# Moving the low halves of the ffn weights from VectorE to GpSimd, and their zero test to ScalarE, in a two-block kernel

### What is the reference?

```python
# block 1, "attn": h1, h2 and fm are MLPs 128 -> 512 -> 128 with gelu
n  = ln(x, ln_g, ln_b)
W1 = mlp(n, h1_w1, h1_b1, h1_w2, h1_b2)
W2 = mlp(n, h2_w1, h2_b1, h2_w2, h2_b2)
W3 = tril(einsum('bzn,bsn->bzs', W1, W2))
t  = ln(gelu(einsum('bzs,bsm->bzm', W3, n)), ln_g, ln_b)
out = x + mlp(ln(x + t, ln_g, ln_b), fm_w1, fm_b1, fm_w2, fm_b2)

# block 2, "ffn": the weights hold -1, 0 and 1 only; tlin(x, w, s) = (x @ w.T) * s
h = silu(tlin(x, w1_w, w1_s)) * tlin(x, w2_w, w2_s)      # gate, 128 -> 512
h = gelu(tlin(h, h1_w, h1_s))                            # layer "a", 512 -> 512
h = gelu(tlin(h, h2_w, h2_s))                            # layer "b", 512 -> 512
return tlin(h, w3_w, w3_s)                               # w3, 512 -> 128
```

### Which lines change?

VectorE's `ffn_w_lo`, one operation per piece, goes. GpSimd makes the low halves in eleven blocks of 512 columns instead (`lo_block`), and its 22 additions into `lo_acc` go. ScalarE reads each finished piece of low halves once, takes absolute values and sums them per partition (`lo_sum`); what it writes besides the sum goes into the piece's place in `raw`. The flag is made from the six sums, the last reduction over `lo_acc` goes, and the loads of pieces 3 to 5 and `y_norm(0)` wait for the sums instead of the low halves. The lists of all engines and `TURNS` are ordered anew; apart from the operations named they hold the same steps.

```diff
+    F_BLOCKS = [(i, c, at + c - c0) for i, (c0, c1, at) in enumerate(F_PIECES) for c in range(c0, c1, DI)]
...
@@ sync
             for i in (3, 4, 5):
-                sp.wait_ge(*ffn_lo.at(0, i - 3))
+                sp.wait_ge(*lo_summed.at(0, i - 3))
                 ffn_piece(i)
...
@@ gpsimd
-            def lo_add(i):
-                c0, c1, _ = F_PIECES[i]
-                pool.wait_ge(*ffn_lo.at(0, i))
-                for w in range(c0, c1, 2 * P):
-                    piece, n = Fw[1][:, w:w + 2 * P].bitcast(f32), lo_added.count
-                    if n:
-                        pool.wait_ge(*lo_added.at(0, n - 1))
-                    nc.gpsimd.tensor_tensor(lo_acc[:, :], lo_acc[:, :] if n else piece, piece, ALU.add).then_inc(*lo_added.done(0, n))
+            def lo_block(n):
+                i, c0, at = F_BLOCKS[n]
+                pool.wait_ge(*ffn_hi.at(0, i))
+                nc.gpsimd.tensor_tensor(Fw[1][:, c0:c0 + DI], raw[:, at:at + DI], Fw[0][:, c0:c0 + DI].bitcast(f32),
+                                        ALU.subtract).then_inc(*ffn_lo.done(0, n))
...
@@ scalar
+            def lo_sum(i):
+
+                c0, c1, at = F_PIECES[i]
+                act.wait_ge(*ffn_lo.at(0, max(n for n, block in enumerate(F_BLOCKS) if block[0] == i)))
+                nc.scalar.activation(raw[:, at:at + c1 - c0], Fw[1][:, c0:c1].bitcast(f32), ACT.Abs,
+                                     accum_out=lo_sums[:, i:i + 1]).then_inc(*lo_summed.done(0, i))
...
@@ vector
-            def ffn_w_lo(i):
-
-                c0, c1, at = F_PIECES[i]
-                dve.wait_ge(*ffn_hi.at(0, i))
-                nc.vector.tensor_tensor_reduce(Fw[1][:, c0:c1], raw[:, at:at + c1 - c0], Fw[0][:, c0:c1].bitcast(f32), 1.0, 0.0,
-                                               ALU.subtract, ALU.max, lo_ends[:, i:i + 1]).then_inc(*ffn_lo.done(0, i))
...
             def lo_test():
-                dve.wait_ge(*ffn_lo.at(0, FP - 1))
-                dve.wait_ge(*lo_added.at(0, lo_added.per - 1))
-                nc.vector.tensor_reduce(lo_ends[:, FP:FP + 1], lo_acc[:, :], mybir.AxisListType.X, ALU.add).then_inc(*lo_reduced.done(0))
-                dve.wait_ge(*lo_reduced.at(0))
-                nc.vector.tensor_scalar(lo_any[:, :], lo_ends[:, :], 0.0, None, ALU.not_equal).then_inc(*lo_tested.done(0))
+                dve.wait_ge(*lo_summed.at(0, FP - 1))
+                nc.vector.tensor_scalar(lo_any[:, :], lo_sums[:, :], 0.0, None, ALU.not_equal).then_inc(*lo_tested.done(0))
...
```

More of the change, by code:

```diff
@@ L423, in _ @@
[L423 to L426, removed]
@@ L429, in _ @@
+            o_shift_(6); xr_b(7); t_r(7); f_r(4); y_r(6); x1_r(7); o_r(7); o_shift_(7); y_r(7); x_shift(); x_end(4); f_r(5)
+            x_end(5); f_r(6); x_end(6); last_rstd(0); last_rstd(1)
         @block.scalar
@@ L584, in _ @@
[L584 to L588, removed]
@@ new lines, in _ @@
+            up_act("h2", 0, 1); ffn_w_hi(2); up_act("h1", 2, 1); n_high(1); t_act(0); ffn_w_hi(3); up_hi("h1", 3, 1)
+            up_hi("h2", 1, 1); lo_sum(1); up_act("h1", 3, 1); up_act("h2", 1, 1); up_hi("h2", 2, 1); nT_high(2)
+            up_act("h2", 2, 1); down_hi("h1", 1); up_hi("h2", 3, 1); up_hi("h1", 0, 2); up_act("h2", 3, 1); ffn_w_hi(4)
+            up_hi("h1", 1, 2); up_act("h1", 0, 2); down_hi("h2", 1); up_act("h1", 1, 2); lo_sum(2); up_hi("h2", 0, 2)
+            up_hi("h1", 2, 2); up_act("h2", 0, 2); up_act("h1", 2, 2); score_hi(0, 1); up_hi("h1", 3, 2); mT_high(0)
@@ new lines, in _ @@
+            gate_hi(1, 0); fm_evict(1); gate_tanh(3, 0); gate_hi(2, 0); up_hi("h1", 0, 4); score_hi(1, 3); t_act(2)
+            gate_hi(3, 0); up_act("h1", 0, 4); up_hi("h1", 1, 4); layer_hi("a", 0, 0); layer_act("a", 0, 0)
+            layer_hi("a", 1, 0); layer_act("a", 1, 0); up_act("h1", 1, 4); layer_hi("a", 2, 0); layer_hi("a", 3, 0)
+            layer_act("a", 2, 0); t_act(3); layer_act("a", 3, 0); up_hi("h1", 2, 4); up_act("h1", 2, 4); up_hi("h2", 0, 4)
+            layer_hi("b", 0, 0); layer_act("b", 0, 0); up_act("h2", 0, 4); layer_hi("b", 1, 0); layer_act("b", 1, 0)
@@ new lines, in _ @@
+            layer_hi("b", 2, 0); layer_act("b", 2, 0); mT_high(2); n_high(4); layer_hi("b", 3, 0); yT_high(1)
+            layer_act("b", 3, 0); up_hi("fm", 0, 2); gate_tanh(0, 1); up_act("fm", 0, 2); gate_tanh(1, 1); up_hi("fm", 1, 2)
+            w3_evict(0); up_act("fm", 1, 2); gate_hi(0, 1); up_hi("h1", 3, 4); up_act("h1", 3, 4); up_hi("fm", 2, 2)
+            gate_hi(1, 1); up_act("fm", 2, 2); down_hi("h1", 4); gate_tanh(2, 1); up_hi("h2", 1, 4); up_hi("fm", 3, 2)
+            up_act("fm", 3, 2); up_act("h2", 1, 4); gate_hi(2, 1); gate_tanh(3, 1); fm_evict(2); up_hi("h2", 2, 4)
@@ new lines, in _ @@
+            up_act("h2", 2, 4); up_hi("h2", 3, 4); gate_hi(3, 1); up_act("h2", 3, 4); layer_hi("a", 0, 1); layer_act("a", 0, 1)
+            down_hi("h2", 4); layer_hi("a", 1, 1); nT_high(5); layer_act("a", 1, 1); f_normalise(0); layer_hi("a", 2, 1)
+            layer_act("a", 2, 1); layer_hi("a", 3, 1); layer_act("a", 3, 1); layer_hi("b", 0, 1); up_hi("h1", 0, 5)
+            score_hi(0, 4); up_act("h1", 0, 5); score_hi(1, 4); up_hi("h1", 1, 5); mT_high(3); up_act("h1", 1, 5)
+            layer_act("b", 0, 1); layer_hi("b", 1, 1); layer_act("b", 1, 1); up_hi("h1", 2, 5); up_hi("fm", 0, 3)
@@ new lines, in _ @@
+            layer_hi("b", 2, 1); up_act("fm", 0, 3); layer_act("b", 2, 1); t_act(4); yT_high(2); up_hi("fm", 1, 3)
+            up_act("h1", 2, 5); layer_hi("b", 3, 1); up_act("fm", 1, 3); layer_act("b", 3, 1); up_hi("h2", 0, 5)
+            up_hi("fm", 2, 3); gate_tanh(0, 2); up_act("h2", 0, 5); up_act("fm", 2, 3); w3_evict(1); gate_tanh(1, 2)
+            gate_tanh(2, 2); gate_hi(0, 2); up_hi("fm", 3, 3); gate_tanh(3, 2); gate_hi(1, 2); up_act("fm", 3, 3); n_high(5)
+            fm_evict(3); up_hi("h1", 3, 5); gate_hi(2, 2); up_act("h1", 3, 5); gate_hi(3, 2); f_normalise(1); up_hi("h2", 1, 5)
@@ new lines, in _ @@
+            down_hi("h1", 5); up_act("h2", 1, 5); layer_hi("a", 0, 2); layer_act("a", 0, 2); layer_hi("a", 1, 2)
+            layer_act("a", 1, 2); layer_hi("a", 2, 2); layer_act("a", 2, 2); layer_hi("a", 3, 2); up_hi("h2", 2, 5)
+            up_act("h2", 2, 5); layer_act("a", 3, 2); up_hi("h2", 3, 5); up_act("h2", 3, 5); layer_hi("b", 0, 2)
+            layer_hi("b", 1, 2); layer_act("b", 0, 2); layer_hi("b", 2, 2); nT_high(6); mT_high(4); down_hi("h2", 5)
+            layer_act("b", 1, 2); layer_act("b", 2, 2); yT_high(3); layer_hi("b", 3, 2); up_hi("fm", 0, 4)
@@ new lines, in _ @@
+            layer_act("b", 3, 2); up_act("fm", 0, 4); score_hi(0, 5); gate_tanh(0, 3); up_hi("fm", 1, 4); gate_tanh(1, 3)
+            up_act("fm", 1, 4); w3_evict(2); up_hi("h1", 0, 6); score_hi(1, 5); gate_hi(0, 3); up_hi("fm", 2, 4)
+            gate_tanh(2, 3); up_act("fm", 2, 4); up_hi("fm", 3, 4); gate_hi(1, 3); up_act("fm", 3, 4); gate_tanh(3, 3)
+            t_act(5); fm_evict(4); gate_hi(2, 3); gate_hi(3, 3); up_hi("h2", 0, 6); up_act("h2", 0, 6); up_hi("h1", 1, 6)
+            up_act("h1", 0, 6); layer_hi("a", 0, 3); layer_hi("a", 1, 3); layer_act("a", 0, 3); layer_act("a", 1, 3)
@@ new lines, in _ @@
+            up_act("h1", 1, 6); layer_hi("a", 2, 3); layer_act("a", 2, 3); layer_hi("a", 3, 3); layer_act("a", 3, 3)
+            f_normalise(2); n_high(6); up_hi("h1", 2, 6); layer_hi("b", 0, 3); up_hi("h1", 3, 6); layer_act("b", 0, 3)
+            up_act("h1", 2, 6); layer_hi("b", 1, 3); up_act("h1", 3, 6); layer_act("b", 1, 3); up_hi("h2", 1, 6)
+            layer_hi("b", 2, 3); up_act("h2", 1, 6); up_hi("h2", 2, 6); layer_act("b", 2, 3); down_hi("h1", 6)
+            up_act("h2", 2, 6); up_hi("h2", 3, 6); up_act("h2", 3, 6); mT_high(5); yT_high(4); layer_hi("b", 3, 3)
@@ new lines, in _ @@
+            layer_act("a", 0, 4); up_act("h1", 2, 7); t_act(6); layer_hi("a", 1, 4); up_hi("h2", 1, 7); layer_act("a", 1, 4)
+            f_normalise(3); layer_hi("a", 2, 4); up_act("h2", 1, 7); layer_act("a", 2, 4); layer_hi("a", 3, 4)
+            up_hi("h1", 3, 7); up_act("h1", 3, 7); up_hi("h2", 2, 7); up_act("h2", 2, 7); layer_act("a", 3, 4)
+            up_hi("h2", 3, 7); layer_hi("b", 0, 4); mT_high(6); up_act("h2", 3, 7); layer_act("b", 0, 4); yT_high(5)
+            up_hi("fm", 0, 6); down_hi("h1", 7); layer_hi("b", 1, 4); up_hi("fm", 1, 6); up_act("fm", 0, 6); up_act("fm", 1, 6)
@@ new lines, in _ @@
+            layer_act("b", 1, 4); layer_hi("b", 2, 4); gate_tanh(0, 5); down_hi("h2", 7); up_hi("fm", 2, 6)
+            layer_act("b", 2, 4); n_high(7); gate_tanh(1, 5); up_act("fm", 2, 6); up_hi("fm", 3, 6); layer_hi("b", 3, 4)
+            layer_act("b", 3, 4); gate_tanh(2, 5); up_act("fm", 3, 6); gate_hi(0, 5); gate_tanh(3, 5); gate_hi(1, 5)
+            w3_evict(4); gate_hi(2, 5); score_hi(0, 7); fm_evict(6); score_hi(1, 7); gate_hi(3, 5); t_act(7)
+            layer_hi("a", 0, 5); layer_act("a", 0, 5); layer_hi("a", 1, 5); layer_act("a", 1, 5); layer_hi("a", 2, 5)
@@ new lines, in _ @@
```

(114 more changed lines are left out.)

393 lines of the change are left out of this document (118 added, 275 removed), and 42 rows, old and new, of the table TURNS.

### Where does the old version spend its time?

The page is one execution under the profiler, slowest core; times in us unless marked ns, Lnnn a source line. Parts: engine busy times, 40 slices in busy tenths (PEclk is TensorE's granted clock), DMA queues, the critical chain, the costliest instruction groups (busy, mean ns, idle before and its releaser), DMA issues.

```text
span 369.3 us, 6089 instructions
## 1 busy us (share of the span) xinstructions
PE 355.1 (96%) x1804; PEld 291.6 (79%) x1804; DVE 334.2 (91%) x999; ACT 303.3 (82%) x540; POOL 134.7 (36%) x208
## 2 busy tenths in 40 slices
...
DMA packets 8404, 9.08 MB, mean 25 GB/s; under 512 B 561, under 2 KB 6194, under 8 KB 8370
## 3 DMA queue, kind: packets, MB, share of 16 engines
...
## 4 chain that ended last, share of the span: by engine, by line
PE 76%; DVE 16%; issue 3%; ACT 3%; POOL 1%; POOLq 0%; DVEq 0%; ACTq 0%
PE bank L1215 10%; PE bank L1217 10%; PE bank L1231 8%; PE bank L1232 7%; PE bank L1099 4%; PE bank L1103 4%; PE bank L1100 4%; PE bank L1115 4%; PE bank L1118 4%; PE bank L1116 4%; PE bank L1142 4%; PE bank L1197 3%; DVE h_hidden_lo L690 3%; PE bank L1200 3%; PE bank L1041 3%
## 5 line engine op out<-in xcount | busy, mean ns | idle before, releaser
L487 ACT ACTIVATE h_hidden_hi<-bank,cols 128x512 fp32r<-128x512 f32 x64 | 44.1, 704 | 9.3 <-PE bank L1103 9.2
L690 DVE TENSOR_TENSOR ffn_gate_lo<-bank,ffn_gate_hi 128x512 fp32r<-128x512 f32 (+1 forms) x72 | 44.2, 623 | 7.4 <-ACT bank L559 6.7
L559 ACT ACTIVATE bank<-bank,cols 128x512 f32<-128x512 f32 (+1 forms) x72 | 44.7, 632 | 0.8
L690 DVE TENSOR_TENSOR h_hidden_lo<-bank,h_hidden_hi 128x512 fp32r<-128x512 f32 x64 | 42.9, 680 | 0.8 <-ACT bank L492 0.8
L492 ACT ACTIVATE bank<-bank,cols 128x512 f32<-128x512 f32 x64 | 42.6, 679 | 0.5
L1215 PE MATMUL bank<-ffn_gate_hi,ffn_w_hi 128*128 128x512 f32 (+1 forms) x108 | 40.0, 376 | 0.0
L1217 PE MATMUL bank<-ffn_gate_lo,ffn_w_hi 128*128 128x512 f32 (+1 forms) x108 | 39.3, 370 | 0.0
L553 ACT ACTIVATE ffn_h_hi<-bank,cols 128x512 fp32r<-128x512 f32 (+1 forms) x36 | 23.4, 654 | 11.4 <-PE bank L1217 6.1
L364 POOL TENSOR_TENSOR XR<-X,ln_x_r 128x512 f32<-128x512 f32 x8 | 8.3, 1040 | 66.9 <-DVE bank L846 66.9
L1197 PE MATMUL bank<-yT_hi,ffn_w_hi 128*128 128x512 f32 (+1 forms) x72 | 27.1, 381 | 0.5 <-DVE raw L893 0.5
L1099 PE MATMUL bank<-aT_hi,attn_w_lo 128*128 128x512 f32 x64 | 26.1, 408 | 0.4 <-DVE attn_w_lo L690 0.2
...
## 6 DMA issues: line engine op xcount, KB each, us to landing
...
```

The costliest lines, as they stand in the source:

```text
L487: nc.scalar.activation(dst, bank(f"{L}u{j}", c)[:, :], ACT.Gelu, bias=bias_of(L, j)).then_inc(*hi[L].done(c, j))
L559: nc.scalar.activation(u, u, ACT.Gelu, scale=cols[:, C_HS[L] + j:C_HS[L] + j + 1]).then_inc(*act2[L].done(c, j))
L690: return nc.vector.tensor_tensor(dst, whole, high.bitcast(f32), ALU.subtract)
```

### How long did it take before?

| what | value |
| --- | --- |
| time, median of 3 runs | 371.78 us (371.12 to 372.99) |
| the profiled execution: its time, its span | 370.99 us, 369.3 us |
| TensorE (PE) busy | 355.1 us, 96% |
| VectorE (DVE) busy | 334.2 us, 91% |
| ScalarE (ACT) busy | 303.3 us, 82% |
| GpSimd (POOL) busy | 134.7 us, 36% |
| chain that ended last | PE 76%, DVE 16%, issue 3%, ACT 3%, POOL 1% |

### What was expected?

VectorE was taken as the limit before 80 us, TensorE for the rest. Of 4 to 5 us of TensorE idle time, less a part taken back by ScalarE, 2.0 us remain: 371.8 - 2.0 = 369.8 us, range 366.5 to 373.3.

### Did it help?

New time over old: 0.9848, so faster.

| | before | after |
| --- | --- | --- |
| time, median | 371.63 us (371.12 to 372.99) | 365.69 us (364.30 to 367.29) |
| ratio of after to before | | 0.9848, 95% interval 0.9803 to 0.9892 |
| profiled execution, its span | 369.3 us | 362.5 us |
| TensorE busy | 355.1 us (96%) | 350.8 us (97%) |
| VectorE busy | 334.2 us | 327.6 us |

The change makes the kernel 1.5% faster, 5.9 us by the medians. The two profiled executions lie 6.8 us apart; that of the changed kernel is the fastest of its four (364.30 us).

The account below looks back on a forecast made before the run.

Parts of the forecast that it names:

- the change acts where VectorE is the limit: Weight splitting before 80 us: VectorE has no slack at 40 to 50 and 60 to 70 us, TensorE follows closely.
- GpSimd's load hardly changes: GpSimd exchanges 22 additions, some 17 us, for 11 subtractions, some 15.5 us.
- what can come off is TensorE's idle time of that stage: Between 20 and 100 us: about 0.6 us idle in each 10 us, some 4 to 5 us, can come off.
- ScalarE's sums take back a part: Six sums, about 6.1 us on ScalarE, full at 40 to 50 us, take back part; 2 us of gain remain.
- the reordering changes nothing: The reordered middle and the end of the program were taken as unchanged.
- the strongest rival: Sums overfill ScalarE at 40 to 50 us; half their 6 us reaches TensorE: about 374.5 us; slower by over 0.5%: 0.23.

### Why the time fell, and why by more than was predicted

The main cause has two parts. Moving the low halves of the ffn weights to GpSimd freed about 7 us of VectorE between 21 and 52 us, and the new orders (the lists of steps of all engines, and the order in which the products share the banks) filled about 5 us of it with VectorE's later work, which the kernel before had to do between 60 and 100 us, when TensorE was waiting for it: there the waits for VectorE ahead of TensorE's weight loads fell from 6.5 to 0.5 us. The new orders alone gained nothing that can be measured, and the freed time in the old orders less than half of the gain. The measured ratios to the kernel before show it:

| | old orders | new orders |
| --- | --- | --- |
| low halves by VectorE | 1 (before) | 0.9989 (0.9962 to 1.0017) |
| low halves and test left out | 0.9933 (0.9910 to 0.9957) | 0.9855 (0.9807 to 0.9903) |
| low halves by GpSimd, sums by ScalarE | 1.0113 (1.0087 to 1.0139) | 0.9848 (0.9803 to 0.9892), the change |

In the old orders leaving the low halves out is worth 2.5 us; in the new ones 0.9989 - 0.9855 of 371 us, 5.0 us. The new orders are worth 0.4 us, which is within the noise, while VectorE makes the low halves, and 2.9 us once it doesn't. The traces say the same without the last store, whose time changes from execution to execution: VectorE's last operation ends at 365.1 us before and at 365.4 us with the new orders and the old work; with the low halves left out it ends at 363.0 us in the old orders and at 360.3 us in the new ones, and with the change at 360.1 us. So the change itself brings 4.9 us; the profiled execution of the changed kernel gained 1.9 us more by a short last store (1.9 us against 3.7), a step that the change doesn't touch.

Point by point:

- **That the change acts where VectorE is the limit: right.** Between 20 and 100 us VectorE was busy for 79.81 of 80 us in the kernel before.
- **That GpSimd's load hardly changes: right.** 134.7 us became 131.1 us.
- **That what can come off is TensorE's idle time of that stage, put at 4 to 5 us: wrong.** Idle time as the trace gives it was 3.9 us between 20 and 100 us before and 3.0 us after, a gain of 0.9 us. TensorE loads weights once per matmul, 291.6 us in all in both kernels, and makes 0.82 us of loads per us in the middle of the kernel, where nothing holds it. Between 20 and 100 us the loads rose from 58.5 to 62.3 us, which at that rate is 4.7 us more work. By the same rate TensorE had lost 8.7 us there before, so more than half of its waiting stood inside matmuls that count as busy. From 60 to 100 us TensorE's busy share was 95% and the share of its weight loads 71%, against 100% and 82% in the middle of the kernel.
- **That ScalarE's sums take back a part: wrong in the changed kernel, and the term that made the forecast too small.** Some 2 to 3 us were taken off for them. With the sums and GpSimd's blocks left out of the changed kernel the ratio was 0.9855 against 0.9848, so they cost nothing that can be measured. ScalarE has room from 60 us on (27.7 us of 40 in the kernel before), and the new orders put two of the six sums there. The other four cost nothing either, though ScalarE is busy for 39.87 us of the 40 from 20 to 60 us. In the old orders, where the sums were put in by one rule, the new work made the kernel 1.1% slower; VectorE waited for ScalarE there, as was feared, but the places and a fall of TensorE's clock have a share in it that is open.
- **That the reordering changes nothing: wrong.** It was put at nothing without a reason, and is worth 2.9 us once VectorE has time to give, by the table above. With the low halves left out in the old orders VectorE stood idle for 5.8 of the 40 us from 20 to 60 us, waiting for ScalarE, and was full from 60 to 100 us. In the changed kernel it had done 52.7 us of other work by 60 us, against 47.7 before and 49.7 with the low halves left out in the old orders.
- **The sum.** 2.0 us were forecast and 5.9 us measured; the range ended at 366.5 us and the time is 365.7 us. Two terms failed: the sums, taken at 2 to 3 us, measured nothing, and the orders, taken at nothing, measured 2.9 us. That the bound of 4 to 5 us lies near the 4.9 us of the change is luck: it was read as idle time, of which only 0.9 us came off, and it left the orders out, without which the freed time brought at most 2.5 us. The time given for the strongest rival has a small slip: half of 6 us on 371.8 us is 374.8 us and not 374.5.

The rival that the orders alone are the cause fell: with the low halves back on VectorE the new orders took 371.2 us. The theory that VectorE's time counts only in the early stage fell as well: about 7.5 us of useless subtractions on VectorE between 206 and 247 us of the changed kernel made it 370.7 us, about 5 us slower, although without them VectorE was busy for only 93% of the 60 us from 200 us on and TensorE showed no idle time there.

Open: the lists with parts exchanged were put together by a rule and not laid anew, so a part of what they lose may be bad places; this holds for the useless subtractions too. Which of the changed lists brings the 2.9 us was not tried, as the order in which the banks are shared ties them together.
